# One change to a two-layer attention and expert kernel: twenty-four gather buffers, bias products per token tile, spline weights prepared in other places

## The diff under test

- **Block 1.** GpSimd prepares experts 0 and 1 (still two pieces a step), VectorE none. SP loads 0 and 1, then the gate, the biases and the shared weights of block 2 (`SharedWeights`), then 2 and 3, and issues the stores of 0 and 1 without awaiting them.
- **Block 2.** GpSimd multiplies all 36 pieces of experts 2 and 3 at the block's start, ahead of its gathers. SP awaits stores 0 and 1 there, since VectorE's tables of the list reuse that memory (VectorE waits for them before the ranking), and then issues store 2, load 4 (after store 2 has landed), store 3 and load 5. The biases of the experts no longer stand as products with ones in front of each tile: ones for the shared experts and the chosen probabilities for the routed ones are put into `mix`, turned by TensorE, and one product per token tile with `b2` is added to the shared experts' sum. The gather buffers are 24, of which 16 lie in the normalised rows, and 20 gathers are issued ahead; four share a semaphore. VectorE prepares 4 and 5 in the routed loop. Position bias and mask of block 3 are loaded here.
- **Block 3.** SP loads 6 and 7 at once; GpSimd prepares 6 and VectorE 7, one piece a step each, from step 5 on. The bias of tile n waits for table n, not for all eight. The stores are not awaited at the end of this block but in the router's, `weights_out`.
- **Block 4.** The ranking reuses the memory of the list.

The diff, cut to its core:

```diff
+                    bias_made(eng, n)
...
-        X_BUFFERS = 6
+        X_BATCH = 4
+        X_BUFFERS = TILES + 2 * X_BATCH
+        X_AHEAD = X_BUFFERS - X_BATCH
...
-                eng.dma_start(gate[:, :], d["gate0"]).then_inc(s_gate, 16)
-                for i in range(SHARED):
-                    eng.dma_start(ws[i][:, :], d["experts0"][i, :, :]).then_inc(s_ws[i], 16)
                 load_next(eng)
                 eng.wait_ge(normed, TILES)
                 eng.dma_start(normed_dram[0:TOKENS, :].rearrange("(t p) c -> p t c", p=P), xn[:, :, :])\
                    .then_inc(saved, 16)
                 eng.dma_start(normed_dram[TOKENS:, :], xn[:, 0, :]).then_inc(saved, 16)
-                eng.wait_ge(zeroed, W_BUFFERS + 1)
-                eng.dma_start(shared_b2[0:SHARED, :], d["b2"][0:SHARED, :]).then_inc(s_b2, 16)
                 for s in to_clear:
                     eng.sem_clear(s)
-                prep.load(eng, 3)
-                prep.load(eng, 4)
+                for e in (0, 1):
+                    eng.wait_ge(prep.stored[e], 32)
+                prep.store(eng, 2)
+                prep.load(eng, 4, 2)
+                prep.store(eng, 3)
+                prep.load(eng, 5, 3)
...
-                    eng.dma_start(b2[n % W_BUFFERS][0:1, :], d["b2"][bass.ds(lot, 1), :])\
                        .then_inc(in_w[n % W_BUFFERS], 16)
...
+                    if e == SHARED - 1 and g == 0:
+                        eng.wait_ge(mixT_ok, 1)
                     for t in range(GROUP):
                         to = ps_dn[:, t, 0, :]
-                        if e == 0:
-                            eng.matmul(to, ones, shared_b2[:, :], start=True, stop=False)
                         for c in range(CH0):
                             mm = eng.matmul(to, hid[s % 2][:, c, t * P:(t + 1) * P],
                                             ws[e][:, FF0 + c * P:FF0 + (c + 1) * P],
-                                            start=False, stop=(e == SHARED - 1 and c == CH0 - 1))
+                                            start=(e == 0 and c == 0), stop=False)
+                        if e == SHARED - 1:
+                            rows = slice(2 * DK * t, 2 * DK * (t + 1))
+                            mm = eng.matmul(to, mixT[rows, g, :], b2[rows, :], start=False, stop=True)
...
+                        eng.wait_ge(mixed, 1)
+                        for g in range(TURNS):
+                            mm = eng.transpose(ps_t[:, g, :], mix[:, g * GROUP:(g + 1) * GROUP, :], ident)
+                        mm.then_inc(mix_turned, 1)
...
-                    eng.matmul(to, ones, b2[n % W_BUFFERS][:, :], start=True, stop=False)
...
-                eng.memset(shared_b2[:, :], 0.0).then_inc(zeroed, 1)
-                for i in range(W_BUFFERS):
-                    eng.memset(b2[i][:, :], 0.0).then_inc(zeroed, 1)
+                eng.memset(mix[:, :, SHARED:], 0.0)
+                eng.memset(mix[:, :, 0:SHARED], 1.0).then_inc(ones_in, 1)
+                for e in (2, 3):
+                    for j in range(prep.PIECES):
+                        prep.piece(eng, e, j)
...
-                for n in range(X_BUFFERS + 2):
+                for n in range(X_AHEAD):
                     gather_x(n)
                 eng.wait_ge(slots_ok, 1)
                 for n in range(SLOT_TILES):
-                    gather_x(n + X_BUFFERS + 2)
+                    gather_x(n + X_AHEAD)
                     scatter_y(n)
...
-                eng.wait_ge(s_gate, 16)
...
+                for e in (0, 1):
+                    eng.wait_ge(prep.stored[e], 32)
...
+                eng.wait_ge(ones_in, 1)
+                eng.wait_ge(chosen_ok, 1)
+                eng.tensor_tensor(mix[:, :, SHARED:SHARED + EXPERTS], chosen[:, :, :], probs[:, :, :], ALU.mult)\
+                   .then_inc(mixed, 1)
...
-                        prep.piece(eng, 3 + n // prep.PIECES, n % prep.PIECES)
+                        prep.piece(eng, 4 + n // prep.PIECES, n % prep.PIECES)
...
     def gpsimd(self, eng, i):
-        for j in range(2 * (i - self.first), 2 * (i - self.first) + 2):
+        rate = len(self.by_gpsimd)
+        for j in range(rate * (i - self.first), rate * (i - self.first + 1)):
             k, piece = divmod(j, self.prep.PIECES)
-            if 0 <= k < len(self.by_gpsimd):
+            if 0 <= k < rate:
                 self.prep.piece(eng, self.by_gpsimd[k], piece)
...
+    def load(self, eng):
+        eng.dma_start(self.gate[:, :], self.d["gate0"]).then_inc(self.loaded, 16)
+        eng.wait_ge(self.zeroed, 1)
+        for t in range(GROUP):
+            rows = slice(2 * DK * t, 2 * DK * t + SHARED + EXPERTS)
+            eng.dma_start(self.b2[rows, :], self.d["b2"]).then_inc(self.loaded, 16)
+        for i in range(SHARED):
+            eng.dma_start(self.ws[i][:, :], self.d["experts0"][i, :, :]).then_inc(self.loaded, 16)
...
+                weights_out(eng)
...
-                    for e in range(3):
-                        prep.load(eng, e)
-                    for e in range(3):
-                        prep.store(eng, e)
-                    for e in range(3):
-                        eng.wait_ge(prep.stored[e], 32)
...
-                          Beside(prep, first=2, by_gpsimd=(0, 2), by_vector=1), x_arrivals=s_x)
...
-                def load1(eng):
-                    eng.dma_start(pos1[:, :, :], d["pos1"]).then_inc(s_tab, 16)
-                    eng.dma_start(mask1[:, :, :], d["mask1"]).then_inc(s_tab, 16)
-                    prep.load(eng, 5)
-                    prep.store(eng, 3)
-                    prep.store(eng, 4)
-                    prep.load(eng, 6, 3)
-                    prep.load(eng, 7, 4)
-                    for s in gelu_done:
-                        eng.sem_clear(s)
-                    for e in (5, 6, 7):
-                        prep.store(eng, e)
-                    for e in range(3, EXPERTS):
-                        eng.wait_ge(prep.stored[e], 32)
...
-                          Beside(prep, first=3, by_gpsimd=(5, 7), by_vector=6, ahead=add_masks), stats)
...
+                            prep.load(eng, 0)
+                            prep.load(eng, 1)
+                            shared.load(eng)
+                            prep.load(eng, 2)
+                            prep.load(eng, 3)
+                            prep.store(eng, 0)
+                            prep.store(eng, 1)
...
+                                      1e-6, stats, Beside(prep, 2, (0, 1), ahead=shared.zero), x_arrivals=s_x)
...
+                        eng.dma_start(pos1[:, :, :], d["pos1"]).then_inc(s_w1, 16)
+                        eng.dma_start(mask1[:, :, :], d["mask1"]).then_inc(s_w1, 16)
...
+                    def load1(eng):
+                        prep.load(eng, 6)
+                        prep.load(eng, 7)
+                        prep.store(eng, 4)
+                        prep.store(eng, 5)
+                        for s in gelu_done:
+                            eng.sem_clear(s)
+                        prep.store(eng, 6)
+                        prep.store(eng, 7)
...
+                              lambda eng, n: eng.wait_ge(s_biased, min(n + 1, WINDOWS // 2)),
+                              lambda eng, logits: None, w, 1e-6, stats,
+                              Beside(prep, 5, (6,), 7, ahead=add_masks), stats)
...
+            def weights_out(eng):
+                for e in range(4, EXPERTS):
+                    eng.wait_ge(prep.stored[e], 32)
```

226 lines of the change are left out of this document (117 added, 109 removed).

## The computation

```python
x = x + L0_conv(_ln_c(x), ...)      # attention of 8 heads, each token to its 7 neighbours, with pos_bias
t = t + L0_ffn(_ln_t(t), ...)       # 2 shared GELU experts on all tokens + top 2 of 8 routed ones
x = x + L1_conv(_ln_c(x), ...)      # attention inside windows of 64 tokens, with pos_bias and mask
t = t + L1_ffn(_ln_t(t), ...)       # top 2 of 8 spline experts
```

```python
# L0_ffn
shared = einsum('ntf,ndf->td', gelu(einsum('td,nfd->ntf', t, sw1) + sb1), sw2) + sb2.sum(axis=0)
probs = softmax(t @ gate_w.T + gate_b); top_v, top_i = top_k(probs, 2)      # cw holds top_v at top_i
oe = einsum('etf,edf->etd', gelu(einsum('td,efd->etf', t, rw1) + rb1), rw2) + rb2[:, None, :]
out = shared + einsum('etd,te->td', oe, cw)
# L1_ffn: each expert is three such layers, the third on the product of the first two
spline = einsum('inc,onc->io', b_splines(x), spline_w * scaler[..., None])
out = silu(x) @ base_w.T + spline
```

## The kernel as it stood

| what | us |
|---|---|
| median of three runs | 1015.76 (1012.39 to 1025.47) |
| the profiled execution, and its span | 1019.45, span 1017.6 |
| block 1, first attention | 0 to 103.22 |
| between, VectorE, TensorE and ScalarE idle | 103.22 to 117.72 |
| block 2 up to the first routed transpose | 117.72 to 199.84 |
| routed loop | 199.84 to 304.04 |
| rest of block 2 | 304.04 to 319.41 |
| block 3, windowed attention | 319.41 to 440.10 |
| between, idle | 440.10 to 456.57 |
| blocks 4 and 5, router and spline experts | 456.57 to 1017.6 |

### Its profile

The page is one execution under the profiler, slowest core; times in us unless marked ns, Lnnn a source line. Parts: engine busy times, 40 slices in busy tenths (PEclk is TensorE's granted clock), DMA queues, the critical chain, the costliest instruction groups (busy, mean ns, idle before and its releaser), DMA issues. The chain is left out here.

```text
span 1017.6 us, 22429 instructions
## 1 busy us (share of the span) xinstructions
PE 826.8 (81%) x7538; PEld 751.6 (74%) x7538; DVE 620.0 (61%) x1382; ACT 592.0 (58%) x1693; POOL 369.8 (36%) x379
## 2 busy tenths in 40 slices
PE   2676299998870357729799999999999999999992
PEld 1565267788770246615479999999999999999992
DVE  2797275054434167727737778877777777777751
ACT  2897143344431269901148787777777777777751
POOL 3688001277753268910111322232332333322111
PEclk9988589999995567757799999999999999999997
DMA  9431791078857943062072464432444441530000
GB/s 370 171 142 61 301 364 51 15 235 245 252 182 248 404 201 132 12 278 89 6 290 98 152 245 124 175 103 86 149 167 151 149 149 57 198 103 11 6 9 6
DMA packets 39171, 157.42 MB, mean 155 GB/s; under 512 B 5193, under 2 KB 23154, under 8 KB 31938
## 3 DMA queue, kind: packets, MB, share of 16 engines
q1 hardware_dynamic: 29746, 146.36, 38.6%
q0 software_dynamic: 9360, 10.23, 5.2%
HBM read 119.81 MB, written 36.77 MB: 154 GB/s over the span
## 5 line engine op out<-in xcount | busy, mean ns | idle before, releaser
L1455 PE MATMUL kan_ps_h<-kan_xf,kan_w 128*128 128x128 f32 x2496 | 305.8, 276 | 2.1 <-DMA kan_w<-w_dram 2.1
L1455 PEld LDWEIGHTS kan_ps_h<-kan_xf,kan_w 128*128 128x128 f32 x2496 | 292.7, 193 | 3.0 <-DMA kan_w<-w_dram 3.0
L1469 PE MATMUL kan_ps_y<-kan_w,kan_hf 128*128 128x128 f32 x1248 | 154.4, 277 | 8.3 <-DVE kan_hf L1607 8.3
L1469 PEld LDWEIGHTS kan_ps_y<-kan_w,kan_hf 128*128 128x128 f32 x1248 | 147.7, 194 | 8.8 <-issue 8.8
L1678 POOL DMA_INDIRECT out<-kan_y_sb,kan_slots_y x39 | 64.0, 1641 | 236.2 <-ACT kan_y_sb L1553 225.5
L367 ACT ACTIVATE a_probs<-a_logits,a_below 128x70 f32<-128x70 f32 (+1 forms) x256 | 86.5, 368 | 29.4 <-DVE a_below L439 29.4
L1599 DVE TENSOR_TENSOR kan_hfar<-kan_ht,kan_hfar 128x1024 f32<-128x1024 f32 x39 | 48.0, 1230 | 84.4 <-ACT kan_hnear L1516 84.4
L785 ACT ACTIVATE f_hid<-f_ps_up,f_wt 128x128 f32<-128x128 f32 x156 | 44.4, 369 | 55.4 <-PE f_ps_up L727 55.4
L1502 ACT ACTIVATE kan_ht<-kan_hu,kan_biases 128x256 f32<-128x256 f32 x156 | 66.2, 496 | 13.5 <-DVE kan_hu L1626 13.5
L800 POOL DMA_INDIRECT f_slot_x<-normed_dram,f_source x39 | 38.4, 985 | 86.2 <-DVE f_source L922 56.3
L1657 POOL DMA_INDIRECT kan_slot_x<-normed_dram,kan_tokens_x x39 | 56.7, 1454 | 30.9 <-POOL kan_tokens_x L1653 30.9
(11 more groups left out here) (253 smaller groups left out, 1787.2 us busy)
## 6 DMA issues: line engine op xcount, KB each, us to landing
kan_w<-w_dram SPq DMA_DIRECT2D x16, 2304.0 KB, 8.8
sw_raw<-in_experts SPq DMA_DIRECT2D x8, 3456.0 KB, 16.2
f_wt<-in_experts SPq DMA_DIRECT2D x39, 514.0 KB
w_dram<-sw_raw SPq DMA_DIRECT2D x8, 2304.0 KB, 11.5
kan_w<-w_dram SPq DMA_DIRECT2D x16, 1152.0 KB, 5.1
w_dram<-sw_raw SPq DMA_DIRECT2D x8, 1152.0 KB, 13.7
sw_scal<-in_scalers SPq DMA_DIRECT2D x8, 384.0 KB, 17.4
f_ws<-in_experts SPq DMA_DIRECT2D x2, 514.0 KB, 4.2
```

What stands on the lines that cost most here:

```text
L1455: mm = eng.matmul(ps_h[n % 2][:, m, :], w12[n % 2][:, at:at + P], rhs, start=(c == 0), stop=(c == BASES))
L1469: mm = eng.matmul(ps_y[n % 2][:, :], lhs, w3[n % 2][:, i * P:(i + 1) * P], start=(i == 0), stop=(i == CH1 * FEAT - 1))
```

## A guess before measuring

Each of five barrier-separated stages had its own bound: store waits, load stalls, ScalarE in the attentions, TensorE in the expert stage. Terms -11 - 14 + 21 - 3 - 29 - 2 = -38 gave 981 profiled, stated as 980 us, range 948 to 1003.

## On the chip

New time over old: 0.9644, so faster.

The changed kernel takes 982.25 us (median of 4 runs, 980.28 to 985.65), the kernel before 1018.79 beside it: a ratio of 0.9644, 95% interval 0.957 to 0.9718. The profiled execution takes 983.29 us with a span of 981.5, 36.1 less than before. The forecast was 980, on the profiled execution 981, which is 38 less.

The account below looks back on a forecast made before the run.

Parts of the forecast that it names:

- First attention, forecast -11: Block 1: VectorE's 16.45 us stop at expert 1's load and ScalarE's 12.30 behind it disappear: -11 us.
- The gap, -14.0: End of block 1: stores 0 and 1 no longer awaited, leaving only a barrier of the 14.50 us idle: -14 us.
- Expert stage, forecast +21: Block 2 up to the routed loop: GpSimd's 36 pieces hold VectorE's normalisations and list steps: +21 us.
- rival A: Expert stage: VectorE is not held by the pieces, +21 becomes 0: 958 us, chance 0.15.
- biases: 0: Expert stage: one bias product per token tile saves 0.39 us a group, under VectorE's delay, so counted as 0.
- Routed loop, forecast -3: Block 2's routed loop: expert weights' load sets the period; the 0.22 us bias product goes, once per three tiles: -3 us.
- Rival C: Routed loop: gathers bound it and 24 buffers free it, -20 for -3: 963 us, chance 0.08.
- Windowed attention, forecast -29: Block 3: shorter wait for bias tables -9.6, ScalarE's stall -17.1, shorter steps -3.2, last pieces +1: -29 us.
- rival D: Windowed attention: keeps a wait or a longer step, +12 us: 992 us, chance 0.08.
- Second gap, forecast -2: Windowed attention's end into router: the 16.47 us wait goes, but the gate queued behind the stores waits instead: -2 us.
- Rival B: Router: the gate is not held behind the stores, -13 for -2: 968 us, chance 0.12.
- rival E: Expert stage's shared products: TensorE's clock stays at its lower level, +54 us: 1026 us, chance 0.04.

Follow-up runs that it names:

- the six buffers: The changed kernel with six gather buffers, each with its own semaphore, and eight gathers issued ahead, instead of 24 buffers: 982.94 us, ratio 0.9638.
- the kernel of 955 us: Against the changed kernel: VectorE prepares expert 2 in the first attention and expert 3 behind the list, bias products grouped, router's gate early: 955.08 us.

## Review

### Why the prediction was right, and where it was not

*First attention, forecast -11, measured -10.0.* Between the two kernels the forecast's path is there. ScalarE's first exponentials stand at 18.21 us instead of 30.11, 11.9 sooner; GpSimd's catch-up takes 3.3 of that back up to the third tile (timelines of the change and of before):

```profile
18.21 0.39 ACT L367 ACTIVATE a_probs<-a_logits,a_below 128x70 f32<-128x70 f32 x1
29.47 0.35 ACT L367 ACTIVATE a_probs<-a_logits,a_below 128x70 f32<-128x70 f32 x1
...
38.09 0.35 ACT L367 ACTIVATE a_probs<-a_logits,a_below 128x70 f32<-128x70 f32 x1
```

Some 2 more come at the end, where the kernel before had steps of 4.62. What the forecast did not see is that the stop alone was not worth it: with VectorE's pieces still there and the stop gone (100.07) only 3 of 103.22 are gained, and the other 7 need VectorE to have no pieces (93.19). It had written that VectorE's leaving "may shorten a step a little". The two do not add, since the pieces are what stood at the stop.

*The gap, -14.0*, as forecast.

*Expert stage, forecast +21, measured +24.9.* The contention was there as described: 19.07 us of normalisations (20.8 forecast), 11.65 us on the start of the shared products (12.6 forecast), scalar steps held for a piece. Left out, the pieces give back 18.6. The rival A falls with the 19.07 us. Two steps failed. First, the path: the forecast led it through VectorE's list, less the 7.46 us of slack. TensorE never waited for the list; it waited for the choice (4.40 us) and was the bound from there on, and VectorE still stood 5.18 us at the list. Second, the term "biases: 0": a bias product of the change costs 0.59 us a token tile, where the old one, by the two rows below from the timeline of the kernel before, made a tile 1.11 us long on the steps of the first expert, 0.20 more than 0.91. 0.39 times 16 that is 6.2 us more, on TensorE's own path, and about the 6.3 that are left without the pieces; grouping gave 5.6 back.

```profile
177.52 0.39 PE L689 MATMUL f_ps_dn<-f_shared_b,consts 128*128 128x128 f32 x2
178.63 0.39 PE L689 MATMUL f_ps_dn<-f_shared_b,consts 128*128 128x128 f32 x2
```

The forecast had counted the products by their number and not looked at their shape. The Trainium skill, page "TensorEngine Tiling (Array Packing)", section "Key Properties", says that a change of the tiling mode drains TensorE; the change goes from 128 rows to 32 and back sixteen times, and the trace is in line with that (0.59 us alone, 0.43 for four in a row) without proving it. The two errors, 18.6 for 21 and 6.2 for 0, did not cancel: the stage is 3.9 us over its forecast, and that the whole comes within 2 us of its 38 is in part luck, since the routed loop, the windowed attention and the second gap gave 4 more than forecast.

*Routed loop, forecast -3, measured -4.3.* That the gathers were not its bound is shown by the six buffers (97.76 us). Rival C falls. That the load of an expert's weights sets the period, as the forecast has it, no run varied.

*Windowed attention, forecast -29, measured -30.3.* The first normalisation comes 3.5 us into the block, against the 14.4 of before; with all tables awaited it comes 11.2 us into the block, and the whole gives 4.3 us back; the other 3 us of the start are the earlier load of position bias and mask. The terms hold one by one: ScalarE's first exponentials come 10.0 us sooner in the block (342.07 before, 328.65 after; forecast 9.6), the second tile's 17.2 more (363.26 and 332.60; forecast 17.1). A wait of 3.23 us for load 7 was left, which the forecast had denied, and all that there is of rival D.

*Second gap, forecast -2, measured -3.5.* The step held: 10.79 us of waiting for the gate stood where the wait for the stores had been; the gate's 4 KB land 14.5 us after their issue, 1.5 in the kernel before. But most of the 3.5 is lost again behind the transposes, which TensorE reaches at the lower clock: from the end of the windowed attention to VectorE's reading of the gate's products it is 28.59 us before (440.10 to 468.69) and 27.65 after. Putting the wait back cost nothing that is clear of the spread, moving the gate gave 13.8. Rival B falls for the change, and is what the gate's move buys.

*The rivals' clocks.* TensorE's granted clock fell to the lower level while it waited for the normalisations and again about the choice (0.50 up to 118.74, 0.82 and 0.64 around it), and was 1.00 from 140.37: rival E shows for some six microseconds, not for fifty.

### What to carry to other kernels

Work that is put beside an engine's chain lengthens the instructions of that chain (here 19.07 us for 4.19), and that price did not go away when the work was moved along the chain; it went away where the engine waits for something else (VectorE behind the list, in the kernel of 955 us) or where the other has none of that work. When a wait at a block's end is moved, look at the first small transfer issued behind the same stores: it inherited the wait until it was issued ahead of them, and TensorE, which stood for it, came back at the lower clock. Count a product by its shape too, and keep products of one shape together.
